# Conditioned attention on one core: one activation table named at the start, and the steps of each engine in another order

### What does this kernel compute?

```python
# x (8, 512, 1024), cond (8, 1024); 16 heads of 64; all float32
scale, shift = split(cond @ W_emb + b_emb)
xn = rms_norm(x, g_norm) * (1.0 + scale) + shift
q, k, v = heads(xn @ W_qkv)                    # W_qkv 1024 x 3072
q = rms_norm(q, g_q);  k = rms_norm(k, g_k)    # over the 64 of a head
attn = softmax(q @ k.T * 64 ** -0.5)
o = attn @ v                                   # heads joined again
out = x + o + o @ W_out                        # W_out 1024 x 1024
```

### What does the change do?

One statement is put at the head of ScalarE's program: it loads the table set `natural_log_exp_and_others`, which holds both Exp and Ln, ahead of everything. No other statement of the program is altered: the functions, shapes, tiles and buffers stay. The lists of steps hold the same steps as before in another order, on TensorE, ScalarE, VectorE and GpSimd throughout and on SyncE in a few places; at the ends of BODY some steps are taken from the next batch's share (the lists of HEAD and BODY now end with `10F2`, `10H1` and the like, and TAIL and BODY begin after them).

Below is the new statement, and the middle of BODY for two engines, cut from lists of some 500 and 250 steps.

```diff
 BODY = {
     "TensorE": """
...
-        4W0 4W1 5C15 6C0 4F3 6C1 4F4 4F5 6C2 4F6 4F7 4W2 4W3 5T0 5T1 6C3 6C4 4W4 4W5 6C5 6C6 5S0 5S1 6C7 5S2 4W6 4W7 6C8
-        6C9 5S3 6C10 5S4 5H0 5S5 6C11 5S6 6C12 5F0 5F1 6C13 5S7 5F2 4G0 6C14 5H1 5W0 5W1 6C15 7C0 5F3 7C1 5F4 5F5 5W2
+        4F3 5C15 4F4 4F5 6C0 4F6 4F7 4W2 4W3 5T0 6C1 6C2 5T1 6C3 6C4 6C5 4W4 4W5 5S0 5S1 6C6 4W6 6C7 5S2 5S3 6C8 6C9
+        6C10 5S4 5H0 5S5 6C11 4W7 5S6 5F0 5S7 5F1 6C12 5H1 6C13 6C14 4G0 6C15 5W0 5F2 7C0 7C1 5F3 5F4 5W1 5W2 5F5 7C2
...
     "ScalarE": """
...
-        4E4 4E5 5T0 5T1 6D0 5Z0 4E6 4E7 6D1 5V0 4O0 4O1 5V1 4U0 4U1 6D2 4J0 5F0 5F1 5E0 5E1 5F2 4G0 5E2 6D3 5F3 4Q0 5E3
+        4E5 5T0 4O0 5T1 6D0 4E6 4E7 6D1 5Z0 4U0 4U1 6D2 5V0 5F0 4O1 5F1 4J0 5V1 5E0 4G0 5E1 5F2 6D3 5E2 5F3 4Q0 5E3 5F4
...
@@ -802,6 +803,7 @@
                         for kt in (2 * n, 2 * n + 1):
                             split_hi(job, slot, kt)
 
+            nc.scalar.preload_act_table_set("natural_log_exp_and_others")
             for kt in range(KT):
                 split_hi(pair_job(0, 0, 0), 0, kt)
             emb_bank = [proj_bank[0], proj_bank[1], score_bank[0], score_bank[1]]
```

More of the change, by code:

```diff
@@ L35 @@
     "TensorE": """
[L36 to L54, removed]
@@ L55 @@
-        9W7 P22 P23 P24 P25 P26 P27 P28 9G0 P29 P30 P31 P32 P33 P34 P35 P36 P37 P38 P39 P40 P41 P42 P43 P44 P45 P46 P47""".split(),
-    "ScalarE": """
[L57 to L70, removed]
@@ L71 @@
-    "VectorE": """
[L72 to L87, removed]
@@ L88 @@
-    "GpSimd": """
[L89 to L95, removed]
+        X0 Z0 X1 0C0 0C1 0C2 X2 0C3 0C4 0C5 0C6 0C7 X3 0C8 0C9 0C10 0C11 0C12 0C13 0C14 0C15 1C0 1C1 1C2 1C3 0T0 0T1 1C4
@@ new lines @@
+        1C5 1C6 1C7 1C8 0S0 0S1 1C9 1C10 0S2 0S3 1C11 0S4 1C12 0H0 0S5 1C13 0S6 0F0 0F1 0S7 1C14 0H1 0F2 1C15 0W0 0F3
+        0F4 2C0 0F5 0W1 0W2 0F6 0F7 2C1 0W3 1T0 1T1 2C2 0W4 2C3 2C4 2C5 1S0 0W5 2C6 1S1 2C7 0W6 0W7 2C8 1S2 1S3 2C9 2C10
+        1H0 2C11 2C12 1S4 1S5 1F0 1F1 2C13 1S6 1S7 1F2 2C14 1F3 0G0 2C15 3C0 1W0 1W1 1H1 3C1 3C2 1F4 1F5 3C3 1F6 1F7 3C4
+        2T0 2T1 3C5 1W2 3C6 3C7 3C8 1W3 2S0 2S1 3C9 3C10 3C11 1W4 2S2 1W5 2S3 3C12 3C13 2S4 1W6 2H0 1W7 2S5 3C14 2F0
+        3C15 2S6 2S7 4C0 4C1 2F1 4C2 2H1 1G0 4C3 4C4 4C5 4C6 2F2 2W0 4C7 2F3 2F4 2W1 2F5 2F6 2W2 2F7 2W3 3T0 3T1 4C8 4C9
@@ new lines @@
+        4C10 4C11 3S0 3S1 4C12 2W4 2W5 4C13 3S2 3S3 4C14 3S4 2W6 3H0 2W7 4C15 3S5 3F0 5C0 3S6 3S7 5C1 5C2 3F1 5C3 5C4
+        3H1 2G0 5C5 3F2 5C6 5C7 3F3 3F4 3W0 3F5 3W1 3F6 3F7 3W2 4T0 4T1 3W3 5C8 5C9 3W4 5C10 4S0 4S1 5C11 5C12 3W5 3W6
+        4S2 5C13 4S3 5C14 4S4 3W7 4S5 5C15 4S6 4H0 4S7 6C0 4F0 4F1 6C1 6C2 4F2 4F3 6C3 6C4 4H1 3G0 6C5 6C6 4W0 4W1 6C7
+        4F4 4F5 4W2 4W3 4F6 4F7 4W4 5T0 4W5 5T1 4W6 6C8 6C9 6C10 6C11 5S0 5S1 6C12 5S2 4W7 5S3 6C13 5S4 5H0 6C14 6C15
+        5S5 5F0 5F1 7C0 5S6 5S7 7C1 5F2 5F3 7C2 5H1 4G0 7C3 5W0 5W1 7C4 5F4 5F5 5W2 5W3 +X0 7C5 7C6 7C7 5F6 5W4 5F7 5W5
@@ new lines @@
+        6T0 6T1 7C8 7C9 7C10 5W6 7C11 6S0 5W7 6S1 +X1 6S2 7C12 7C13 7C14 6S3 6S4 +X2 6S5 7C15 8C0 6S6 6S7 8C1 8C2 6H0
+        8C3 6H1 6F0 8C4 6F1 5G0 8C5 8C6 6F2 8C7 +X3 6W0 6F3 6W1 6W2 6F4 6F5 6F6 6F7 6W3 7T0 7T1 6W4 8C8 8C9 8C10 8C11
+        7S0 6W5 8C12 7S1 7S2 8C13 8C14 7S3 6W6 6W7 7S4 7S5 7H0 8C15 7S6 9C0 7F0 7F1 9C1 7S7 7F2 7F3 9C2 7H1 7W0 6G0 9C3
+        7W1 7F4 9C4 9C5 7F5 7W2 7F6 7W3 7F7 8T0 9C6 8T1 9C7 9C8 9C9 7W4 7W5 8S0 8S1 9C10 9C11 7W6 7W7 8S2 9C12 8S3 9C13
+        8S4 8H0 9C14 9C15 8S5 10C0 10C1 7G0 8S6 8F0 10C2 10C3 8S7 10C4 10C5 10C6 8H1 8F1 10C7 8F2 8F3 8F4 8W0 8F5 8F6
@@ new lines @@
+        8W1 8F7 8W2 9T0 9T1 8W3 8W4 10C8 10C9 10C10 10C11 8W5 9S0 10C12 9S1 10C13 9S2 8W6 8W7 9S3 10C14 9H0 10C15 9S4
+        9S5 9F0 9F1 P0 P1 P2 P3 9S6 9F2 9S7 9F3 P4 P5 9H1 8G0 P6 P7 9F4 P8 P9 9F5 9F6 9W0 9W1 9F7 10T0 P10 10T1 P11 P12
+        P13 9W2 10S0 9W3 10S1 P14 P15 10S2 10S3 P16 P17 P18 9W4 P19 P20 10H0 P21 P22 P23 P24 P25 P26 P27 P28 P29 9W5
+        10S4 P30 P31 10S5 P32 10S6 P33 P34 P35 9W6 9W7 10F0 10S7 P36 P37 10F1 10H1 P38 10F2 P39 P40 P41 9G0 P42 P43 P44
+        P45 P46 P47""".split(),
@@ new lines @@
+    "ScalarE": """
+        X0 Y0 Y1 1L0 1L1 X1 Y2 Y3 1L2 1L3 0D0 X2 Y4 Y5 0D1 X3 Y6 Y7 0D2 0D3 0V0 2L0 2L1 2L2 2L3 1D0 0T0 0T1 1D1 0Z0 1D2
+        0V1 0F0 0F1 0E0 0E1 0F2 1D3 0E2 0F3 3L0 0F4 0F5 0E3 0E4 0F6 0F7 3L1 0E5 1T0 1T1 2D0 0E6 0E7 3L2 3L3 2D1 1V0 1Z0
+        1V1 0O0 0U0 2D2 0U1 0O1 0J0 1F0 1F1 1E0 1E1 1F2 1F3 0G0 2D3 4L0 4L1 4L2 1E2 1E3 0Q0 1F4 1F5 4L3 3D0 1F6 1F7 +A0
+        2T0 2T1 3D1 1E4 1E5 +A1 1O0 2Z0 1E6 1E7 +A2 3D2 +A3 2V0 1U0 1U1 1O1 2F0 2V1 5L0 3D3 1J0 5L1 2E0 2F1 2E1 1G0 5L2
+        4D0 5L3 2F2 2E2 4D1 2F3 2F4 2E3 2F5 2F6 2F7 2E4 2E5 3T0 3T1 1Q0 4D2 3V0 2E6 2E7 2O0 3Z0 3V1 2O1 2U0 4D3 6L0 6L1
+        2U1 6L2 3F0 2J0 3E0 3F1 5D0 2G0 6L3 3E1 3F2 5D1 3F3 3F4 3E2 3F5 3E3 3F6 3F7 3E4 4T0 4T1 2Q0 3E5 3E6 4Z0 3E7 5D2
+        4V0 3O0 4V1 3O1 3U0 7L0 7L1 5D3 3U1 4F0 4F1 4E0 3J0 4E1 4F2 4F3 7L2 6D0 3G0 7L3 4E2 4E3 3Q0 6D1 4F4 4F5 4E4 4E5
+        4F6 4F7 4E6 5T0 4E7 5T1 5Z0 5V0 6D2 4O0 4O1 4U0 6D3 4U1 5F0 5F1 5E0 4J0 5F2 5F3 5E1 5V1 4G0 5E2 5E3 4Q0 5F4 5F5
+        5E4 5E5 5O0 7D0 +X0 7D1 5F6 5F7 5E6 5E7 6T0 6T1 6V0 7D2 6Z0 6V1 5U0 +X1 5U1 7D3 +X2 5O1 5J0 6F0 8D0 6E0 5G0 6F1
+        6E1 6F2 8D1 5Q0 6E2 +X3 6F3 6E3 6F4 6F5 6E4 6F6 6F7 6E5 7T0 7T1 6O0 6E6 8D2 7Z0 6E7 6O1 6U0 6U1 8D3 7V0 7V1 7F0
+        7F1 6J0 7E0 7F2 7F3 7E1 6G0 9D0 7E2 7E3 6Q0 7F4 7F5 7E4 7F6 7E5 7F7 8T0 8T1 7E6 9D1 7E7 9D2 8V0 8V1 7U0 7U1 7O0
+        8Z0 9D3 7J0 L0 7O1 7G0 L1 8F0 10D0 L2 L3 8E0 7Q0 8F1 8E1 8F2 10D1 8F3 8F4 8E2 8F5 8F6 8E3 8F7 8E4 9T0 9V0 8E5
+        9T1 10D2 8E6 8E7 8O0 9Z0 8U0 8U1 10D3 L4 L5 8J0 9F0 9F1 8O1 9E0 9E1 9V1 L6 9F2 9F3 L7 8G0 9F4 9F5 9F6 9E2 9E3
+        9F7 10T0 10T1 9E4 L8 9E5 10V0 L9 L10 9E6 10Z0 L11 9E7 9U0 9U1 9J0 10F0 10E0 10V1 10F1 10E1 9G0 10F2""".split(),
@@ new lines @@
+    "VectorE": """
+        X0 Y0 1L0 X1 Y1 X2 0D0 1L1 1L2 1L3 Y2 0M0 0D1 X3 Y3 0M1 0D2 0M2 0D3 0M3 2L0 2L1 2L2 1D0 2L3 0T0 1M0 0T1 1D1 0S0
+        0S1 1M1 0S2 0S3 1D2 0S4 0H0 0S5 0S6 0S7 0F0 1M2 0H1 1D3 0F1 0F2 0F3 0F4 1M3 3L0 3L1 0F5 1T0 1T1 2D0 0F6 0F7 1S0
+        2M0 1S1 2D1 3L2 3L3 1S2 1S3 0O0 2M1 1H0 0N0 2D2 0N1 1S4 1S5 2M2 1S6 0J0 1F0 1F1 1S7 0O1 0G0 2D3 1H1 4L0 4L1 2M3
+        4L2 1F2 1F3 3D0 4L3 3M0 2T0 2T1 3D1 2S0 1F4 1F5 3M1 2S1 2S2 1F6 1F7 2S3 1O0 2S4 2H0 3D2 2S5 1N0 1N1 3M2 1O1 2S6
+        2S7 3D3 5L0 1J0 +A0 +A1 3M3 2H1 2F0 5L1 1G0 4D0 2F1 +A2 2F2 4D1 +A3 2F3 5L2 4M0 4M1 5L3 2F4 2F5 3T0 3T1 3S0 3S1
+        4D2 2F6 2F7 3S2 3S3 3S4 4M2 3H0 2O0 3S5 2O1 3S6 4D3 3S7 2N0 2N1 4M3 6L0 2J0 6L1 6L2 3H1 3F0 2G0 5D0 6L3 5D1 3F1
+        3F2 3F3 5M0 5M1 3F4 4T0 4T1 3F5 3F6 4S0 4S1 4S2 5D2 3F7 4S3 4S4 5M2 4S5 3O0 4H0 3O1 3N0 5D3 3N1 7L0 4S6 4S7 5M3
+        3J0 7L1 4F0 4H1 6D0 4F1 3G0 7L2 4F2 4F3 6D1 7L3 4F4 4F5 4F6 +B0 6M0 6M1 5T0 4F7 5T1 5S0 5S1 5S2 6D2 5S3 4O0 4O1
+        5H0 6M2 5S4 5S5 6D3 4N0 4N1 5S6 5S7 I0 4J0 5F0 6M3 5H1 5F1 4G0 5F2 5F3 +X0 5F4 5F5 7D0 7D1 7M0 5F6 5F7 6T0 7M1
+        6T1 6S0 +X1 7D2 6S1 6S2 5O0 5N0 6S3 6S4 7M2 6S5 +X2 7D3 6S6 5N1 6S7 6H0 7M3 6H1 5J0 5O1 6F0 8D0 5G0 +X3 8D1 6F1
+        6F2 6F3 6F4 8M0 6F5 8M1 7T0 7T1 7S0 8D2 6F6 6F7 7S1 8M2 7S2 7S3 7S4 7H0 6O0 6N0 6N1 8D3 7S5 7S6 7S7 7F0 6J0 7H1
+        7F1 8M3 6O1 6G0 7F2 7F3 9D0 7F4 7F5 9M0 8T0 8T1 9D1 7F6 7F7 8S0 9M1 8S1 8S2 8S3 9D2 7N0 7N1 8H0 9M2 7O0 8S4 9D3
+        7J0 L0 7O1 9M3 8S5 8S6 7G0 8S7 L1 10D0 8H1 8F0 L2 8F1 10D1 L3 8F2 8F3 8F4 10M0 10M1 9T0 8F5 I1 9T1 9S0 10D2 8F6
+        8F7 9S1 9S2 9S3 8O0 10M2 9H0 8N0 8N1 9S4 9S5 10D3 L4 8J0 10M3 8O1 R0 L5 9S6 9S7 9F0 9F1 L6 L7 9H1 8G0 9F2 9F3 I2
+        R1 10T0 R2 10T1 10S0 10S1 9F4 R3 L8 L9 10S2 10S3 L10 L11 R4 9F5 R5 9F6 R6 9F7 10S4 10S5 9N0 9N1 10H0 R7 10S6 9J0
+        10S7 10H1 R8 10F0 R9 10F1 R10 R11 9O0 9O1 9G0 11D0 10F2""".split(),
@@ new lines @@
+    "GpSimd": """
+        X1 1L0 1L1 X3 1L2 0D0 X5 0D1 X7 1L3 0D2 0D3 1D0 2L0 2L1 1D1 0V0 0V1 1D2 2L2 2L3 1D3 0U0 0U1 0U2 0U3 3L0 3L1 2D0
+        3L2 2D1 0U4 0U5 2D2 1V0 3L3 1U0 4L0 2D3 1V1 1U1 3D0 1U2 0Q0 4L1 4L2 4L3 3D1 1U3 +A0 +A1 1U4 1U5 3D2 2V0 2V1 5L0
+        3D3 +A2 +A3 4D0 5L1 4D1 2U0 2U1 5L2 2U2 1Q0 5L3 4D2 2U3 2U4 2U5 3V0 3V1 6L0 4D3 5D0 6L1 5D1 3U0 3U1 6L2 6L3 3U2
+        3U3 2Q0 5D2 3U4 3U5 7L0 5D3 4V0 4V1 7L1 6D0 6D1 3Q0 7L2 7L3 4U0 4U1 4U2 4U3 4U4 6D2 4U5 6D3 5V0 5V1 4Q0 5U0 5U1
+        5U2 7D0 5U3 7D1 +X0 +X1 5U4 5U5 6V0 6V1 7D2 +X2 +X3 7D3 +X4 +X5 5Q0 +X6 8D0 6U0 8D1 +X7 6U1 6U2 8D2 6U3 6U4 6U5
+        7V0 7V1 8D3 9D0 7U0 7U1 6Q0 7U2 7U3 9D1 7U4 7U5 8V0 9D2 9D3 L0 8V1 L1 L2 L3 10D0 10D1 8U0 8U1 8U2 8U3 9V0 7Q0
+        10D2 8U4 8U5 L4 10D3 L5 L6 L7 9U0 9V1 L8 L9 L10 9U1 L11 10V0 9U2 9U3 9U4 9U5 10U0 10V1""".split(),
@@ L96 @@
     "SyncE": """
         1G0 1G1 0H0 0H1 2G0 1H0 2G1 1H1 3G0 2H0 3G1 2H1 4G0 3H0 4G1 3H1 +X0 +X1 +X2 +X3 5G0 4H0 5G1 4H1 6G0 5H0 6G1 5H1
-        7G0 6H0 7G1 6H1 E0 E1 G0 7H0 G1 7H1 8W0 8W1 9W0 9W1 10W0 10W1 G2 H0 G3 H1 O0 E2 O1 G4 H2 G5 H3 E3 O2 E4 O3 E5 O4
-        H4 H5 E6 O5 E7 O6 11W0 11W1 E8 O7 O8 E9 E10 O9 O10 E11 +E0 +E1 12W0 O11""".split(),
```

(23 more changed lines are left out.)

121 lines of the change are left out of this document (70 added, 51 removed).

### What did one profiled run look like?

One profiled execution on the slowest core, in us unless ns is written; L12 is line 12 of the kernel. 1 busy time (PEld: TensorE's weight loads), 2 busy tenths in 40 slices (PEclk: granted clock), 3 DMA queues, 4 the chain that ended last, 5 costly groups with the idle time before them and its releaser, 6 DMA issues.

```text
span 2397.6 us, 34561 instructions
## 1 busy us (share of the span) xinstructions
PE 2270.6 (95%) x12112; PEld 2020.9 (84%) x12112; DVE 1723.2 (72%) x2779; ACT 1696.2 (71%) x3165; POOL 1241.2 (52%) x1264
## 2 busy tenths in 40 slices
...
GB/s 358 175 178 177 94 93 181 240 106 106 106 130 225 112 97 106 172 232 106 81 111 173 198 106 106 106 200 152 106 106 117 235 130 101 87 124 237 130 141 36
DMA packets 71260, 346.22 MB, mean 144 GB/s; under 512 B 7600, under 2 KB 43440, under 8 KB 47536
## 3 DMA queue, kind: packets, MB, share of 16 engines
...
HBM read 293.65 MB, written 50.33 MB: 143 GB/s over the span
## 4 chain that ended last, share of the span: by engine, by line
PE 54%; ACT 12%; DVE 12%; issue 6%; POOL 4%; DMA 1%; SPq 0%; POOLq 0%; ACTq 0%; DVEq 0%
PE proj_bank L517 11%; PE proj_bank L518 11%; PE proj_bank L519 11%; PE pv_bank L632 3%; PE score_bank L607 3%; DVE pt_lo L932 3%; PE flip_bank L620 3%; PE flip_bank L622 3%; PE pv_bank L633 3%; ACT L745 2%; ACT k_hi L733 2%; ACT probs L766 1%; DVE probs L946 1%; ACT pt_hi L772 1%; ACT probs L747 1%
## 5 line engine op out<-in xcount | busy, mean ns | idle before, releaser
L517 PE MATMUL proj_bank<-w_split,xn_hi 128*128 128x384 f32 x2048 | 698.5, 341 | 20.5 <-DVE qk_stage L967 19.9
L1039 POOL TENSOR_TENSOR probs<-probs 128x512 f32<-128x512 f32 x384 | 520.0, 1356 | 379.1 <-DVE pt_lo L932 373.9
L518 PE MATMUL proj_bank<-w_split,xn_hi 128*128 128x384 f32 x2048 | 690.0, 337 | 0.0
L519 PE MATMUL proj_bank<-w_split,xn_lo 128*128 128x384 f32 x2048 | 689.8, 337 | 0.0
L932 DVE TENSOR_TENSOR pt_lo<-probs,pt_hi 128x512 fp32r<-128x512 f32 x512 | 432.2, 872 | 105.3 <-ACT pt_hi L772 104.1
L517 PEld LDWEIGHTS proj_bank<-w_split,xn_hi 128*128 128x128 f32 x2048 | 386.1, 189 | 51.1 <-DVE qk_stage L967 26.8
L518 PEld LDWEIGHTS proj_bank<-w_split,xn_hi 128*128 128x128 f32 x2048 | 386.0, 188 | 25.3
L519 PEld LDWEIGHTS proj_bank<-w_split,xn_lo 128*128 128x128 f32 x2048 | 385.6, 188 | 0.0
L766 ACT ACTIVATE probs<-flip_bank 128x512 f32<-128x512 f32 x512 | 291.0, 598 | 125.2 <-PE flip_bank L622 120.2
L921 DVE TENSOR_REDUCE neg_max<-score_bank 128x1 f32<-128x512 f32 x512 | 340.5, 685 | 22.4 <-PE score_bank L607 15.1
...
L772 ACT CAST pt_hi<-probs 128x512 fp32r<-128x512 f32 x512 | 304.6, 621 | 32.1 <-PE pv_bank L633 25.5
...
...
## 6 DMA issues: line engine op xcount, KB each, us to landing
...
```

Of the source, the lines that this page charges most:

```text
L517: nc.tensor.matmul(dst, a_hi, w_hi, start=(kt == 0), stop=False)
L518: nc.tensor.matmul(dst, a_hi, w_lo, start=False, stop=False)
L519: mm = nc.tensor.matmul(dst, a_lo, w_hi, start=False, stop=(kt == KT - 1))
L1039: op = nc.gpsimd.tensor_tensor(e[:, dst, :], e[:, src, :], e[:, dst, :], ALU.add)
```

### How fast was the old version?

| | before |
|---|---|
| time, median of 3 runs | 2399.88 us (2398.07 to 2403.83) |
| profiled execution, its own time | 2399.36 us |
| its span | 2397.6 us |
| TensorE matmul (PE) busy | 2270.6 us, 95% |
| VectorE (DVE) busy | 1723.2 us, 72% |
| ScalarE (ACT) busy | 1696.2 us, 71% |
| GpSimd (POOL) busy | 1241.2 us, 52% |
| granted TensorE clock, mean | 0.992 of full speed |

### What happened to the run time?

Change in run time: -4.9%.

| | before | after |
|---|---|---|
| time, median of 4 runs | 2400.35 us (2398.07 to 2403.83) | 2282.56 us (2281.67 to 2282.82) |
| span of the profiled execution | 2397.6 us | 2280.8 us |
| TensorE matmul busy / idle | 2270.6 / 127.0 us | 2228.7 / 52.1 us |
| ScalarE busy | 1696.2 us | 1525.5 us |
| granted TensorE clock, mean | 0.992 | 0.999 |

The ratio of the times is 0.9507 (95% interval 0.9491 to 0.9524): 118 us faster, where 58 us had been forecast.

The account below looks back on a forecast made before the run. The prediction took TensorE to bound the kernel nearly everywhere, busy 2270.6 of 2397.6 us. From 2399.9 us it took 38 us of waits for the multiplication and 20 us of other waits, giving 2342 us, range 2305 to 2385 us.

Parts of the forecast that it names:

- The direction and its mechanism: In the softmax's normalisation, without both loads VectorE's L946 releases the flip bank 2.57 us earlier; chance of faster 0.90.
- 20 for other waits: TensorE's waits for pt_lo (21.1 us) and the drained projection bank (19.9 us): half of them would go, 20 us.
- the new order, counted as even: Reordered lists of steps: no work added or removed, gaps closed and opened, mostly waits for VectorE; no gain counted.
- the chain's price: TensorE's waits for L946 to release the flip bank, 30.4 and 7.6 us: all 38 us should go.
- the idle time as the limit: On TensorE, matmuls stay what they are, so the change can win only the 127.0 us in which it idles.
- a floor: TensorE idles 5.4 of 200 us in its fullest stretch; some 65 us over 2400 us that reordering wouldn't go far below.

### Why the time fell twice as far as predicted

**Main cause.** Before, each of the 64 pairs of heads had two table loads of 1283 ns on ScalarE, one ahead of the Ln and one ahead of the Exp of the softmax's normalisation. These loads are the main cause. Loading one set with both functions at the start, with the order of before ("the table alone" below), gave 2304.8 against 2401.5 us: 96.7 of the 118 us. The new order without that load gave 2389.1 us, 12.4 us; on top of the table it is worth 22.3 us (2304.8 to 2282.6).

**The direction and its mechanism were right.** The prediction said that the chain Ln, Exp, VectorE's multiplication (L946), flip bank, TensorE is where the loads hurt, and that these waits would go. They went. The place of the loads counts, and not only ScalarE's added work: against the 2304.8 us without them, 128 loads cost 34.5 us right behind the Exp (2339.3 us), 60.0 us ahead of two of ScalarE's drain steps (2364.8 us), and 96.7 us inside the chain.

**Where the missing 60 us lie.** The forecast was 58 us: 38 for TensorE's waits for the multiplication and 20 for other waits, all of it idle time of TensorE. With the table alone that idle time fell by 59.9 us (127.0 to 67.1), about the 58. TensorE's busy time, which the prediction took as fixed, fell by 33.9 us as well (2270.6 to 2236.7), and the new order, counted as even, took another 15.0 us of idle and 8.0 us of busy time. These make the 116.8 us by which the span fell.

**What the chain's price left out.** The prediction took 30.4 and 7.6 us, what TensorE's matmuls waited for L946. The same row of before shows more, its duration min/median/max in ns first:

```profile
L946 DVE TENSOR_TENSOR probs<-flip_bank,probs x64: 691/692/693, 112.0 to 2377.4; 128x512 f32<-128x512 f32 x64
its engine sat idle before it (us, times) until:
  ACT probs L747: 140.8, 57
who waited for it (us, times):
  PEld flip_bank L620: 44.4, 40
  PE flip_bank L620: 30.4, 40
  PEld flip_bank L580: 9.8, 7
  PE flip_bank L580: 7.6, 7
```

First, VectorE itself stood still 140.8 us in front of this step, 2.5 us each time, which holds up its later steps too. TensorE's wait for a projection bank that VectorE drains (`qk_stage`) goes with it: 19.9 us, 12.5 us with one load per pair ahead of the Ln (VectorE idle for 68.4 us), 6.7 us with no loads (10.8 us), and 6.5 us with both loads behind the Exp (10.9 us). The prediction gave such knock-on waits 20 us by guess, half of those for `qk_stage` and for the low part of the probabilities (`pt_lo`). With the table alone the first fell by 13.2 us and the second not at all (21.1 to 21.9 us), but smaller waits that the prediction hadn't named fell too. In all TensorE's idle time apart from the waits for the multiplication fell by some 20 us, so that the 20 us came out right by luck. Second, TensorE's weight loads (PEld) waited 44.4 and 9.8 us where its matmuls show 30.4 and 7.6, 54.2 against 38.0 us: a matmul's modelled end lies behind the start of the next one, and hides the first part of each wait. One pair before, ScalarE and then TensorE:

```profile
1200.06 0.60 ACT L766 ACTIVATE probs<-flip_bank 128x512 f32<-128x512 f32 x1 [0.21 <-PE flip_bank L622]
1200.67 1.28 ACT L745 ACT_TABLE_LOAD   x1
1201.97 0.60 ACT L745 ACTIVATE probs<-flip_bank 128x512 f32<-128x512 f32 x1
1202.58 1.28 ACT L747 ACT_TABLE_LOAD   x1
1203.88 0.63 ACT L747 ACTIVATE probs<-probs 128x512 f32<-128x512 f32 x1
```

```profile
1203.25 0.39 PE L633 MATMUL pv_bank<-pt_lo,v_split 128*128 128x512 f32 x1
1205.29 0.50 PE L620 MATMUL flip_bank<-q_split,k_hi 128*128 128x512 f32 x1 [1.65 <-DVE probs L946]
```

The next matmul starts 2.04 us after the last; back to back such matmuls start 0.23 us apart. So 1.81 us were lost, and 1.65 are shown.

And the same steps with the table alone:

```profile
1156.23 0.60 ACT L766 ACTIVATE probs<-flip_bank 128x512 f32<-128x512 f32 x1 [0.16 <-PE flip_bank L622]
1156.73 0.59 ACT L745 ACTIVATE probs<-flip_bank 128x512 f32<-128x512 f32 x1
1157.35 0.63 ACT L747 ACTIVATE probs<-probs 128x512 f32<-128x512 f32 x1
```

From the start of the exponential ahead of the Ln to the start of the normalisation's Exp it is 3.82 us before and 1.12 us with the table alone: 2.70 us for two loads. By the Trainium skill, "ScalarE: Activation LUTs", section "Table sets: the hidden batching unit", a Ln and then an Exp need one load, since natural_log_exp_and_others holds both; the trace agrees, with 1 load for 64 such pairs. By the Trainium skill, "ScalarE: Activation LUTs", section "What ACT_TABLE_LOAD costs", a switch to a different set takes about 1283 ns for the load, as measured here, and a drain of about 1380 ns beside it; here the second part does not show, since two loads took 2.70 us in all.

**The step that failed: the idle time as the limit.** The prediction said that TensorE's matmuls stay what they are, that only its 127.0 idle us could be won, and that some 65 us of them were a floor, scaled up from the fullest stretch. After the change 52.1 us are idle, and TensorE's busy time fell too, by 41.9 us, with the same 12112 matmuls. Two parts of that are seen. One is the hidden start of each wait, as above (the weight loads' waits for L946 alone show 16.2 us more than the matmuls'). The other is the clock, some 17 us: the mean granted clock was 0.992 before and 0.999 after, so (1 - 0.992) x 2397.6 = 19.2 us against (1 - 0.999) x 2280.8 = 2.3 us of full-speed time were not granted. The loss is visible in stretches like this one of before:

```profile
core 0: us, PE busy (x) PEld busy (x) DVE busy (x) ACT busy (x) POOL busy (x), PEclk, DMA share, GB/s
1350.00:1354.00 4.00, 4.00 (x24) 3.88 (x23) 1.78 (x4) 3.94 (x6) 1.21 (x2) 1.00 0.00 0
1354.00:1357.00 3.00, 0.80 (x5) 0.48 (x4) 2.63 (x5) 0.84 (x3) 0.00 (x0) 1.00 0.00 0
1357.00:1360.50 3.50, 3.50 (x14) 3.10 (x14) 2.96 (x6) 0.46 (x3) 2.45 (x3) 0.60 0.02 5
...
1066.00:1070.00 4.00, 4.00 (x23) 3.78 (x23) 3.82 (x8) 0.53 (x3) 2.46 (x3) 1.00 0.25 40
```

TensorE waited 2.2 us for a projection bank, and then ran a stretch at 0.60, a mix of 1.2 and 2.4 GHz, with 14 matmuls in 3.5 us where 24 fit into 4 us at full clock. The same wait of 2.2 us stands at 773.3 and 1940.2 us, with a stretch at 0.51 and 0.57 behind it. But it also stands at 1065.8 and 1649.2 us, with the clock at 1.00 behind it (last row). So a short idle stretch can be followed by a second loss, in rows that count as busy, but isn't always. After the change no such wait is left, and the low clock in the middle of the run is gone.

**The second step that failed: the new order was counted as even.** It wasn't: with the table it brings 22.3 us. TensorE's wait for `pt_lo` fell from 21.9 us with the table alone to 10.0 us, and ScalarE is further ahead of TensorE at the Ln (33.3 us of waiting there against 18.0). Which of the moved steps do this wasn't tried.

**What stays open.** Inside the chain the loads hold up both the flip bank and VectorE's list; no run took these two apart, and their shares are not known. With the new order and the loads still in, TensorE's wait for the multiplication was only 6.2 us in the row that had 30.4, VectorE still stood 116.1 us in front of it, and the kernel took 2389.1 us; so taking away the wait that shows didn't give the time back, but that run has other steps moved as well. The cost grows faster than the number of loads (19.6 us for one ahead of the Ln, 96.7 us for both). That fits a slack of about one load at TensorE, where the wait in that row is nothing, 3.0 and 30.4 us for no load, one and two. Whether the load between Ln and Exp alone would cost as little as the one ahead of the Ln isn't known.
